# Full 128-row operands for the short products of the feed-forward phase, and another place for one addition on GpSimd

### Which function is being tuned?

```python
for l in range(3):
    h_neigh = segment_sum(h[src], dst, n) / deg
    rst = relu(h @ W_self[l] + h_neigh @ W_neigh[l] + b[l])
    h = rst / max(norm(rst), EPS)
x = x + h                                    # x2 in the kernel
xn = layer_norm(layer_norm(x), ln_g, ln_b)
probs = softmax(xn @ Wg)                     # 8 experts
top_p, top_i = top_k(probs, 2)
conf = top_p / top_p.sum(-1)
hid = gelu(einsum('bsd,edh->bseh', xn, W1) + b1)   # 8 experts x 64 = 512 columns
o = einsum('bseh,ehd->bsed', hid, W2) + b2
combined = einsum('bskd,bsk->bsd', take(o, top_i), conf)
x = x + layer_norm(layer_norm(x) + combined, out_g, out_b)
```

### What does the change do?

The operands of TensorE's short products get zeros up to 128 rows or columns. `c2row` and `b1s` go from 2 to 128 partitions (b1s is zero below row 2, so what c2row holds there adds nothing), `b2s` and `spread` from 48 to 128, and the array W48 of 48 columns becomes W128, whose columns 48 to 127 are set to zero once at the start of the phase; its transpose and the copy of that, WTT, are 128 partitions high. The instructions of a step are as many as before. On GpSimd `xob`, which adds out_b to x2 of a tile, waits also for the x2 of this step and comes ahead of the gather `by_node`, which follows it until then.

```diff
-        b2s = sb("b2s", [6 * EXPERTS, D], F16)
-        spread = sb("spread", [6 * EXPERTS, D], F16)
+        b2s = sb("b2s", [P, D], F16)
+        spread = sb("spread", [P, D], F16)
...
-        c2row = sb("c2row", [2, P], F16)
-        b1s = sb("b1s", [2, D], F16)
+        c2row = sb("c2row", [P, P], F16)
+        b1s = sb("b1s", [P, D], F16)
...
-        W48 = lt(2 * GROUP * 3 * EXPERTS, F16).rearrange("p (i t j n) -> p i t j n", i=2, t=GROUP, j=3)
-        WTT = [lt(P // 2, F16, 6 * EXPERTS) for i in range(4)]
+        W128 = lt(GROUP * P, F16).rearrange("p (i t n) -> p i t n", i=2, t=GROUP)
+        WTT = [lt(P // 2, F16) for i in range(4)]
...
                 pool.wait_ge(f3.xn, (t + 1).n)
+                pool.wait_ge(f3.x2, min(t.t + 6, T))
                 pool.tensor_tensor(X2[t.slot(X2_RING)], X2[t.slot(X2_RING)], obb[:, :], ALU.add).then_inc(f3.xob, 1)
...
-            run_tiles(T, [(7, gather), (5, by_node), (-2, xob), (4, norm3), (3, pow_of_group), (-9, zr_of),
+            run_tiles(T, [(7, gather), (-2, xob), (5, by_node), (4, norm3), (3, pow_of_group), (-9, zr_of),
                           (-10, put_out)], 2)
...
-                act.activation(WTT[i][:, :], psWT[0:6 * EXPERTS, 0:P], ACT.Copy).then_inc(f3.wtt, 1)
+                act.activation(WTT[i][:, :], psWT[:, 0:P], ACT.Copy).then_inc(f3.wtt, 1)
...
+                link(dve.memset(b1s[:, :], 0.0))
...
+                link(dve.memset(spread[:, :], 0.0))
+                link(dve.memset(b2s[:, :], 0.0))
...
             s = ph[3]
+            dve.memset(W128[:, :, :, 6 * EXPERTS:P], 0.0).then_inc(f3.pad, 1)
...
-                    w = dve.tensor_tensor(W48[:, i, 0:k, j, :].rearrange("p t (k e) -> p t k e", k=2), hotb[:, i, 0:k, :, :],
+                    w = dve.tensor_tensor(W128[:, i, 0:k, 2 * EXPERTS * j:2 * EXPERTS * (j + 1)].rearrange(
+                        "p t (k e) -> p t k e", k=2), hotb[:, i, 0:k, :, :],
                                           part[:, 0:k, :].unsqueeze(3).to_broadcast([P, k, 2, EXPERTS]), ALU.mult)
...
                 after(pe, f3.wtt, t.t)
-                pe.transpose(psWT[0:6 * EXPERTS, 0:P], W48[:, t.group % 2, t.place, :, :].rearrange("p j n -> p (j n)"),
-                             iden16[:, :]).then_inc(f3.wt, 1)
+                pe.wait_ge(f3.pad, 1)
+                pe.transpose(psWT[:, 0:P], W128[:, t.group % 2, t.place, :], iden16[:, :]).then_inc(f3.wt, 1)
```

More of the change, by code:

```diff
@@ L208, in __init__ @@
         self.w48 = sem("f3_w48")
+        self.pad = sem("f3_pad")
         self.wt = sem("f3_wt")
@@ L1111, in bias1_parts @@
                 link(dve.tensor_scalar(sq[0:2, 2, :], b1h, iden[0:2, 0:1], None, ALU.mult))
-                link(dve.scalar_tensor_tensor(b1s[:, :], sq[0:2, 1, :], iden[0:2, 1:2], sq[0:2, 2, :], ALU.mult, ALU.add))
+                link(dve.scalar_tensor_tensor(b1s[0:2, :], sq[0:2, 1, :], iden[0:2, 1:2], sq[0:2, 2, :], ALU.mult, ALU.add))
             def last_scales():
@@ L1141, in bias2_parts @@
                 link(dve.tensor_scalar(expert_no[:, :], row_bits[:, 1:2], 1.0 / P, None, ALU.mult))
-                link(dve.tensor_scalar(spread.rearrange("p (e h) -> p e h", e=EXPERTS),
+                link(dve.memset(spread[:, :], 0.0))
+                link(dve.memset(b2s[:, :], 0.0))
+                link(dve.tensor_scalar(spread[0:rows, :].rearrange("p (e h) -> p e h", e=EXPERTS),
                                        iota_row[0:rows, 0:EXPERTS].unsqueeze(2).to_broadcast([rows, EXPERTS, HIDDEN]),
@@ L1150, in bias2_parts @@
                 link(dve.tensor_scalar(small[0:rows, 4:5], rowmask[:, 0:1], -1.0, 1.0, ALU.mult, ALU.add))
-                link(dve.scalar_tensor_tensor(b2s[:, :], lo48, small[0:rows, 4:5], hi48, ALU.mult, ALU.add))
+                link(dve.scalar_tensor_tensor(b2s[0:rows, :], lo48, small[0:rows, 4:5], hi48, ALU.mult, ALU.add))
             for m in range(N_FIRST):
```

### What does the profiler show before the change?

One profiled execution on the slowest core, in us unless ns is written; L12 is line 12 of the kernel. 1 busy time (PEld: TensorE's weight loads), 2 busy tenths in 40 slices (PEclk: granted clock), 3 DMA queues, 4 the chain that ended last, 5 costly groups with the idle time before them and its releaser, 6 DMA issues.

```text
span 2457.1 us, 45264 instructions
## 1 busy us (share of the span) xinstructions
PE 2220.1 (90%) x15947; PEld 1184.9 (48%) x15947; DVE 1875.8 (76%) x4197; ACT 996.7 (41%) x1698; POOL 1324.2 (54%) x1475
## 2 busy tenths in 40 slices
PE   2998899877999999997999999956999999999998
PEld 0444344333444444443444444423666666666665
DVE  4778886555788787876878787846898888888864
ACT  1322111112333333333333333337666666666651
POOL 3861005752555555543444444346777777778753
PEclk9999999998999999998999999976999999999999
DMA  4443336853455555544444444443333333333310
GB/s 125 139 142 126 108 130 129 115 104 109 158 167 168 167 167 166 169 142 145 164 166 171 167 164 166 167 140 116 102 119 105 112 105 111 109 109 111 101 39 38
DMA packets 146470, 323.00 MB, mean 131 GB/s; under 512 B 30793, under 2 KB 30967, under 8 KB 146247
## 3 DMA queue, kind: packets, MB, share of 16 engines
q1 hardware_dynamic: 90487, 154.68, 21.6%
q0 software_dynamic: 55760, 165.43, 20.7%
HBM read 175.81 MB, written 144.83 MB: 130 GB/s over the span
## 4 chain that ended last, share of the span: by engine, by line
PE 49%; DVE 19%; issue 13%; POOL 11%; ACT 6%; DMA 1%; DVEq 0%; POOLq 0%; ACTq 0%
PE psS L485 16%; PE psY L485 11%; PE psY L1689 10%; POOL slot_table L627 4%; POOL node_info L627 4%; DVE R L1316 3%; DVE YB L1200 3%; DVE HT L1193 3%; ACT HH L873 2%; PE psY L1691 2%; POOL scl L722 2%; DVE HH L1340 2%; PE psT L1606 2%; PE psA L1646 1%; PE psA L1647 1%
## 5 line engine op out<-in xcount | busy, mean ns | idle before, releaser
L485 PE MATMUL psY<-w_n,HT 128*128 128x512 f16 x2844 | 672.7, 387 | 81.9 <-DVE HT L1193 76.4
L485 PE MATMUL psS<-w_s,HT 128*128 128x512 f16 x2844 | 652.5, 379 | 0.0
L485 PEld LDWEIGHTS psY<-w_n,HT 128*128 128x128 f16 x2844 | 266.0, 99 | 473.1 <-DVE HT L1193 168.6
L485 PEld LDWEIGHTS psS<-w_s,HT 128*128 128x128 f16 x2844 | 268.5, 98 | 280.3
L865 ACT ACTIVATE RR<-R 128x512 f32<-128x512 f32 x237 | 149.8, 632 | 289.0 <-DVE R L1316 288.3
L729 POOL DMA_INDIRECT y_rows<-YB,poutT x158 | 161.3, 1021 | 188.3 <-DVE YB L1200 159.9
L722 POOL TENSOR_TENSOR scl<-ssm,halfpow 128x1 f32<-128x1 f32 x158 | 88.8, 562 | 286.1 <-DVE ssm L1334 286.1
L485 PE MATMUL psS<-w_w,raw 128*128 128x512 f16 x948 | 217.6, 379 | 0.0
L829 ACT ACTIVATE HH<-R 128x512 f16<-128x512 f32 x79 | 49.8, 630 | 372.8 <-DVE R L1181 330.1
L1210 DVE SCALAR_TENSOR_TENSOR SB<-psS,downs,bias 128x512 f32<-128x512 f32 x237 | 177.9, 751 | 12.4 <-PE psS L485 10.2
L1340 DVE SCALAR_TENSOR_TENSOR HH<-RR,scl,HH 128x512 f16<-128x512 f32 x158 | 118.8, 752 | 89.3 <-ACT HH L873 89.3
(11 more groups left out here) (277 smaller groups left out, 3861.2 us busy)
## 6 DMA issues: line engine op xcount, KB each, us to landing
self_rows<-SB SPq DMA_DIRECT2D x236, 256.0 KB
Sl<-self_rows SPq DMA_DIRECT2D x158, 256.0 KB
X<-in_x_dram SPq DMA_DIRECT2D x78, 256.0 KB
y_rows<-YB SPq DMA_DIRECT2D x78, 256.0 KB
raw<-in_L_gnn_W_neigh_dram SPq DMA_DIRECT2D x12, 256.0 KB
raw<-in_L_gnn_W_self_dram SPq DMA_DIRECT2D x12, 256.0 KB
y_rows<-YB,poutT POOLq DMA_INDIRECT x158, 3.0
raw<-in_L_ffn_W_dram SPq DMA_DIRECT2D x8, 256.0 KB
```

What stands on the lines that cost most here:

```text
L485: mm = eng.matmul(acc, lhs[:, a, c, :], w[:, bpart, c, :], start=(n == 0), stop=(stop and n == 3 * KC - 1))
```

### How fast was the old version?

| | before |
|---|---|
| device time, median of 3 runs | 2459.49 us (2458.72 to 2461.57) |
| profiled execution, its own time | 2458.82 us |
| its span in the profile | 2457.1 us |
| mean granted TensorE clock | 0.965 |
| last phase, 1950 to 2050 us: PE / DVE / ACT / POOL busy | 95.65 / 87.36 / 62.65 / 73.46 us of 100, clock 0.97 |
| last phase, 2050 to 2150 us: the same | 97.10 / 88.27 / 63.96 / 77.73 us of 100, clock 0.99 |
| last phase, 2350 to 2400 us: the same | 50.00 / 32.23 / 21.80 / 23.53 us of 50, clock 1.00 |

### What happened to the run time?

Faster: a run takes 3.2% less time than it did.

The kernel after takes 2379.85 us (median of 4 runs, 2377.51 to 2384.95) against 2459.1 us for the kernel before in the same rounds. The ratio is 0.9682, with a 95% interval from 0.9662 to 0.9702: 3.2% faster, 79 us. The profiled execution has a span of 2378.1 us.

The account below looks back on a forecast made before the run. TensorE was taken to bound the last phase, with GpSimd pacing too after the change; 82 us from steady steps and about 12 from the rest, 94 off 2459.5, gave 2365 us, range 2342 to 2405 in 8 cases of 10.

Parts of the forecast that it names:

- That the extra time sits at the changes: TensorE's step: about 0.1 us for each of 13 changes between short and full operands; zeros remove them, 1.3 us a step.
- That moving the addition saves VectorE 0.8 us in a group's step: Step making a group's weights: with `xob` beside x2's statistics and combine, ahead of most held products, VectorE loses perhaps 0.8 us.
- That after the change GpSimd would pace beside TensorE: Last phase: GpSimd, 7.4 us busy a step plus nearly 1 us of issue, paces too; four steps take 33.3 us.
- The sum: Whole kernel: 1.25 us for each of some 66 steady steps, 82 us, plus about 12 us: 94 us off 2459.5.
- 12 us for the rest: Outside the steady steps: about 12 us saved, mostly at the end where TensorE works alone.

### Why the forecast held for the zeros and failed for the addition on GpSimd

**The main cause.** In the kernel before the last phase was paced by TensorE: it was busy for 384 us of 400, and the other 16 it waited for VectorE's combine, once in four steps. It lost about 0.10 us at every change between products of different operand size: all 128 rows and columns of the array, 48 rows, 48 columns, or 2 rows. The zeros remove 13 such changes a step, and TensorE's own step goes from 9.2 us to 7.9. With the zeros alone the kernel took 2369.4 us, beside 2378.1 us for the whole change and 2439.0 us for the kernel before on the same chip: they are the whole gain, and a little more. Of the 1.3 us a step about 1.0 arrived, since VectorE, held by GpSimd's addition, then became the limit.

**That the extra time sits at the changes: right, and shown.** The forecast read it from the distance between starts: a block of 12 full products and one of 2 rows took 0.94 us where 13 products of 0.056 us make 0.73. After the change the block takes 0.72 us. With operands left short and only the four 2-row products of a tile put side by side, `up` fell from 3.73 to 3.11 us, and the kernel by 2.1%, so a short product among short ones costs no more than a full one. The last tiles, where TensorE works alone, confirm the size: 7.69 us a tile before and 6.44 after, 1.25 us for 12 changes.

In the Trainium skill, the page "TensorEngine Tiling (Array Packing)", section "Key Properties", says that changing the tiling mode drains TensorE. The trace agrees in that something is paid at each change, 0.10 us here; that the short products run in another such mode, no run shows.

**That moving the addition saves VectorE 0.8 us in a group's step: wrong, the step that failed.** The weights of four tiles are made in one step, the group's step. In the kernel before, the addition on GpSimd stretched the three small products of these weights (2.22 us instead of 0.50) and `flo` (VectorE's subtraction that makes the low part of the hidden values). The forecast moved it beside x2's statistics and the combine and expected that it would hold little there. The statistics and the combine are indeed not held (0.69 and 0.73 us where they ran beside it). But on GpSimd the edge gather still stands ahead of the addition, so it starts 0.9 us or more after x2 is done, and it is long, 1.28 us. In the group's step it holds the cast of 8 elements a partition, 1.95 us instead of 0.17; in the other steps it runs on into `flo`, whose mean rose from 1305 to 1485 ns. The hold was moved, not removed. Added up over VectorE's groups in 400 us, against their means where the addition has one column, it is an estimated 1.3 us a step in the kernel before, 1.3 with the whole change and 1.0 with the zeros alone. With the addition moved and no zeros it fell to about 0.7 us a step, and even so the kernel was no faster (2462.9 us against 2452.0 on the same chip): TensorE waited for the combine in two steps of four instead of one, about as long in all. On the same chip the kernel with the zeros and the addition in its old place was 8.7 us faster than with the addition moved; the forecast had the move worth 0.2 us a step, some 13 us of gain.

**That after the change GpSimd would pace beside TensorE: wrong engine.** It is VectorE, busy for 391.9 of 400 us, and part of that is waiting for GpSimd's addition. With the addition cut to one column and all else kept, the time fell from 0.968 of the kernel before to 0.953, VectorE's `flo` took 683 ns and the cast 172, and TensorE paced again at 7.9 us a step, which is what the forecast had taken for three steps of four.

**The sum.** The forecast had 1.25 us a step over 66 steady steps and 12 us for the rest, 94 us. Measured from VectorE's combines of tile 10 and tile 70, a step went from 9.63 to 8.59 us, 1.04 us; over these 60 steps that is 62 us. The 8 steps behind them gave 9 us, and the end after the last combine went from 113.0 to 99.1 us, 14 us. The first ten steps of the phase took 2 us longer, and it began 4 us later. Together 79 us. The shortfall is in the steady steps, 1.04 us instead of 1.25, and it comes from the hold that the move was to take away: with the addition on one column a step takes 7.88 us.

Some 7 of the 79 us are a gain that the forecast did not have: five steps of the kernel before were each about 1.4 us longer because TensorE's granted clock fell to 1.2 GHz for about 3.4 us (9.3 us instead of 7.9), and the kernel after has no such fall in its steady steps. Four of the five lie in the 60 steps, 0.1 of the 1.04 us a step. That the total lay 15 us and not 22 from the forecast is luck.

**Who is held by GpSimd.** In these traces VectorE waited out GpSimd's addition with products of two operands from SBUF (`flo`, the product that makes the result, the low part of the normalised rows), with the small cast, and with the 128x128 fp16 comparison that builds a tile's selection matrix (1.2 us on average instead of 0.30 where it met the addition in the kernel before). It did not with the statistics (one operand) or the combine (one operand in PSUM). The Trainium skill, page "SBUF — State Buffer", section "SBUF: two separate sides", has VectorE and GpSimd share one pair of ports under an exclusive lock, taken by VectorE's instructions with two SBUF inputs or in a two-port mode, and gives them to whichever starts first; the trace agrees on the lock, at 1.87 us instead of 0.75 for one such product. On who comes first it does not: by the profile the cast began 0.64 us ahead of the addition and was held all the same. GpSimd's times in the profile are rough, so this stays open.

### What carries over to other kernels?

Where TensorE paces, read the distance from start to start, not the length: a short product that costs more than its columns, and full products beside it that do too, point to a price per change of operand size. Fill the short operands with zeros; that adds no columns. Putting the short products side by side saves the changes too (2.1% here), but the form of it measured here broke the sums. And before moving a long GpSimd instruction away from a VectorE instruction that it stretches, look at what stands in the new place, tiny casts included, and at what on GpSimd still stands ahead of it. An engine that shows 98% busy may be waiting in part: by the same estimate some 15% of VectorE's busy time was this hold.

### What did the runs show of the hardware that was not expected?

- The full products beside a short one pay too: 12 of them took 0.78 us beside a 2-row product and 0.67 beside a padded one.
- A cast of 128x8 elements took 1.95 us beside GpSimd's addition of 128x512, and 0.17 without it: it ended with the addition, however small its own work. The hold reaches instructions that began up to 0.68 us before the addition's start in the profile, while GpSimd was in a gather: `flo` then took 2.5 us instead of 0.68. The gather itself does not hold them: with the addition on one column a cast at 1956.38 us, wholly beside a gather (1956.27 to 1957.31), took 0.17 us. Where the hold really begins is open.
- The change was worth 79 us on one chip (2459.1 to 2379.85) and 61 us on another (2439.0 to 2378.09). The kernel paced by VectorE hardly differs between the chips, the one paced by TensorE does. The five falls of the clock in the kernel before make up about 7 us on the first chip; no trace of that kernel was taken on the other, so whether it has them there, and where the rest comes from, is open.
